# Distance products that share a PSUM bank, three steps' key loads moved into the attention, and five key buffers

### What does this kernel compute?

```
x = x + tanh(g_xattn[0]) * align(ctx_1024, layernorm(x))      # dynamic time warping
x = x + tanh(g_ffn[0])   * block(layernorm(x))                # causal attention, 8 experts, top 2
x = x + tanh(g_xattn[1]) * cross(layernorm(x), ctx_1024, mask, Wq, Wk, Wv, Wo)
x = x + tanh(g_ffn[1])   * fp4_ffn(layernorm(x))

def align(small, large):                                      # per batch: 1024 rows, 512 columns
    D[i, j] = sqrt(max(|small_i|^2 + |large_j|^2 - 2 small_i . large_j, 0))
    R[i, j] = D[i, j] + min(R[i-1, j], R[i, j-1], R[i-1, j-1])
    path    = backtrack R from the last corner to the first
    out[j]  = sum of small_i over the (i, j) on the path
```

### What was edited?

In `dtw_costs` the products of a slab are grouped so that a bank of 512 columns holds as many as fit: 10, 8, 6, 5, 4 and 4 for the six widths, 40 groups in all. `tiles(g)` makes all products of a group side by side in one bank, and one `close(g)` adds the norms to all of them, with a moving operand that repeats the slab's norms. A bank is free again when every product of the group four before has been taken. Two groups are made ahead of the sums of squares and a third behind them, then three are closed. VectorE's and ScalarE's instructions read a column range of a bank, and wait for a group. In `backtrack` there are five key buffers. In `CrossHeads` the loads of steps 1 to 3 move from `load_first` to the head of `load`.

```diff
-KEEP = 3
+KEEP = 5
 ...
+        groups, place = [], {}
+        for q, (a, z) in enumerate(cuts):
+            per = 512 // (z - a)
+            for k0 in range(0, RB, per):
+                ks = range(k0, min(k0 + per, RB))
+                for k in ks:
+                    place[q * RB + k] = (len(groups), (k - k0) * (z - a))
+                groups.append((q, ks))
+        first_of = [q * RB + ks[0] for q, ks in groups]
 ...
-                    if n >= 4 + RB:
-                        pe.wait_ge(rectified, n - 3 - RB)
-                    elif n >= 4:
-                        pe.wait_ge(clipped, n - 3)
+                    if g >= 4:
+
+                        n = first_of[g - 3]
+                        if n > RB:
+                            pe.wait_ge(rectified, n - RB)
+                        else:
+                            pe.wait_ge(clipped, n)
 ...
-                    nc.tensor.matmul(ps[n % 4][:, 0:z - a], share[:, :], rows_j[:, a:z], start=False,
-                                     stop=True).then_inc(prod, 1)
+                    nc.tensor.matmul(ps[g % 4][:, 0:len(ks) * (z - a)], share[:, :],
+                                     ap_of(row, 0, [row.ap[0], [0, len(ks)], [1, z - a]]), start=False, stop=True,
+                                     skip_group_check=True).then_inc(prod, 1)
 
-                for n in range(4):
-                    tiles(n)
+                tiles(0)
+                tiles(1)
 ...
                 last.then_inc(normed, 1)
+                tiles(2)
                 pe.wait_ge(told, 16)
                 pe.wait_ge(jnormed, 1)
-                for n in range(4):
-                    close(n)
-                for n in range(4, len(cuts) * RB):
-                    tiles(n)
-                    close(n)
+                for g in range(3):
+                    close(g)
+                for g in range(3, len(groups)):
+                    tiles(g)
+                    close(g)
 ...
-                    act.wait_ge(prod, n + 1)
+                    g, c = place[n]
+                    act.wait_ge(prod, g + 1)
 ...
-        for p in range(1, NG):
-            self.load_step(sp, p)
-
     def load(self, sp):
         n2 = self.units
+        for p in range(1, NG):
+            self.load_step(sp, p)
```

More of the change, by code:

```diff
@@ L343, in _, with tiles, close @@
             def _(pe):
-                def tiles(n):
-                    (a, z), k = cuts[n // RB], n % RB
-                    if n >= 4 + RB:
-                        pe.wait_ge(rectified, n - 3 - RB)
-                    elif n >= 4:
-                        pe.wait_ge(clipped, n - 3)
[L351 to L358, removed]
-                    nc.tensor.matmul(ps[n % 4][:, 0:z - a], share[:, :], rows_j[:, a:z], start=False,
-                                     stop=True).then_inc(prod, 1)
-                for n in range(4):
-                    tiles(n)
+                def tiles(g):
+                    q, ks = groups[g]
+                    a, z = cuts[q]
+                    if g >= 4:
[4 more added lines that the diff above has]
+                            pe.wait_ge(clipped, n)
+                    for k in ks:
+                        c = place[q * RB + k][1]
+                        for h in range(DH):
+                            for b in range(B):
+                                nc.tensor.matmul(ps[g % 4][32 * b:32 * b + 32, c:c + z - a], ctxT[:, b, h, k:PADI:RB],
+                                                 xnT[:, h, b * S + a:b * S + z], start=(h == 0 and k == ks[0]), stop=False,
+                                                 tile_position=(0, 32 * b), skip_group_check=True)
+                def close(g):
+                    q, ks = groups[g]
+                    a, z = cuts[q]
+                    row = rows_j[:, a:z]
+                    nc.tensor.matmul(ps[g % 4][:, 0:len(ks) * (z - a)], share[:, :],
[3 more added lines that the diff above has]
+                tiles(1)
                 for b in range(B):
@@ L396, in _ @@
                 for k in range(RB):
-                    dve.wait_ge(prod, k + 1)
-                    nc.vector.tensor_scalar(stage[0][:, 0:WIDTHS[0], k], ps[k % 4][:, 0:WIDTHS[0]], norms[:, k:k + 1], 0.0, ALU.add,
+                    g, c = place[k]
+                    dve.wait_ge(prod, g + 1)
+                    nc.vector.tensor_scalar(stage[0][:, 0:WIDTHS[0], k], ps[g % 4][:, c:c + WIDTHS[0]], norms[:, k:k + 1], 0.0, ALU.add,
                                             ALU.max).then_inc(clipped, 1)
@@ L496, in rectify @@
                                 act.wait_ge(stored[j], 16)
-                    nc.scalar.activation(stage[q % 2][:, 0:z - a, k], ps[n % 4][:, 0:z - a], ACT.Relu,
+                    nc.scalar.activation(stage[q % 2][:, 0:z - a, k], ps[g % 4][:, c:c + z - a], ACT.Relu,
                                          bias=norms[:, k:k + 1]).then_inc(rectified, 1)
@@ L1914, in load_first, with load @@
                      ones[:, 0:NH * self.keys].bitcast(BF16)).then_inc(self.came, 16)
+    def load(self, sp):
+        n2 = self.units
         for p in range(1, NG):
             self.load_step(sp, p)
-    def load(self, sp):
-        n2 = self.units
         for p in range(NG, STEPS):
```

### What does the profiler show before the change?

How to read it: one execution, slowest core, us unless ns; L and a number is a source line. 1 busy time by engine, 2 the same in 40 slices (tenths; PEclk the granted TensorE clock), 3 DMA queues, 4 the chain that set the end, 5 groups by cost and what they waited for, 6 DMA issues and landing times. The chain is left out here.

```text
span 2556.8 us, 37341 instructions
## 1 busy us (share of the span) xinstructions
PE 1810.9 (71%) x12012; PEld 1047.7 (41%) x12076; DVE 1589.8 (62%) x6659; ACT 961.8 (38%) x1796; POOL 264.1 (10%) x239
## 2 busy tenths in 40 slices
PE   6999830394727888852596950699999999814875
PEld 3776520142625555442264640334343343313553
DVE  4479999898657888731010112767767777266984
ACT  1355432352004666620110200256666666512331
POOL 2000000000000000004000022000000000034652
PEclk8555555697868999975798985699999999956997
DMA  3011110234010000002505016222222220010000
GB/s 118 28 59 55 60 59 26 65 130 154 2 63 9 2 10 10 2 17 102 177 17 181 25 47 138 55 55 42 35 62 42 42 42 1 1 34 1 1 0 33
DMA packets 92069, 127.89 MB, mean 50 GB/s; under 512 B 11624, under 2 KB 69410, under 8 KB 90750
## 3 DMA queue, kind: packets, MB, share of 16 engines
q1 hardware_dynamic: 74196, 95.99, 13.6%
q10 hardware_dynamic: 14640, 22.28, 2.5%
q0 software_dynamic: 3072, 7.53, 1.0%
HBM read 85.41 MB, written 41.24 MB: 50 GB/s over the span
## 5 line engine op out<-in xcount | busy, mean ns | idle before, releaser
L1195 DVE CUSTOM_DVE_ANT_0 xam_junk<-xam_s,xa_mask_q 128x512 bf16<-128x512 f32 x512 | 339.6, 690 | 151.0 <-PE xam_s L1100 150.0
L1268 ACT ACTIVATE xam_exp<-xam_s 128x512 f32<-128x512 f32 x512 | 301.4, 598 | 184.9 <-PE xam_s L1134 129.6
L1100 PE MATMUL xam_s<-xa_kT,xa_qT 96*128 96x512 bf16 x512 | 201.5, 396 | 16.5 <-DVE xam_max L1195 13.1
L1131 PE MATMUL xam_s<-xa_qT,xa_kT 99*128 99x512 bf16 x512 | 196.7, 384 | 9.1 <-ACT xam_exp L1268 8.9
L1134 PE MATMUL xam_s<-xa_mask_k,identb 128*128 128x512 bf16 x452 | 172.2, 381 | 0.0
L353 PE MATMUL ps_d<-xnT,ctxT 128*32 128x112 f32 (+4 forms) x3168 | 158.0, 348 | 10.0 <-ACT stage L497 8.8
L430 DVE TENSOR_TENSOR_SCAN cost<-m,cost,dist_chunk 128x33 f32<-128x33 f32 x576 | 164.2, 285 | 0.2 <-issue 0.2
L1195 DVE CUSTOM_DVE_ANT_0 l0m_junk<-l0m_s,l_tri_q 128x128 bf16<-128x128 f32 (+3 forms) x256 | 118.7, 488 | 43.0 <-PE l0m_s L1100 40.3
L359 PE MATMUL ps_d<-rows_j,share 4*128 4x112 f32 (+4 forms) x396 | 140.6, 456 | 0.8 <-ACT rows_j L469 0.8
L1717 PE MATMUL ex_up<-ex_xT,ex_w 128*128 128x512 f32 x256 | 121.3, 634 | 25.6 <-DVE ex_xT L1749 13.4
L1147 PE MATMUL xam_o<-xam_exp,xa_vt 128*32 128x512 f32 x1024 | 137.2, 605 | 0.0
(11 more groups left out here) (329 smaller groups left out, 3601.7 us busy)
## 6 DMA issues: line engine op xcount, KB each, us to landing
xa_kT<-keys_d SPq DMA_DIRECT2D x96, 128.0 KB, 4.6
dist_chunk<-dist SPq DMA_DIRECT2D x36, 264.0 KB
values_d<-kv_values SPq DMA_DIRECT2D x16, 512.0 KB, 2.7
ex_w<-L_ffn_W ACTq DMA_DIRECT2D x8, 1024.0 KB, 18.8
ex_w<-L_ffn_W SPq DMA_DIRECT2D x8, 1024.0 KB, 16.2
xa_mask<-mask_BxSxS_ik SPq DMA_DIRECT2D x4, 2048.0 KB, 11.6
xa_vt<-values_d SPq DMA_DIRECT2D x16, 512.0 KB, 6.6
keys_d<-kv_keys SPq DMA_DIRECT2D x16, 384.0 KB, 2.5
```

Source lines behind the costliest of these rows:

```text
L1100: nc.tensor.matmul(ps1[n % 2][:, 0:w], qT[0:STK, slot(g, h), qt * P:(qt + 1) * P], kT[0:STK, slot(g, h), f * 512:f * 512 + w], start=True, ...
L1131: nc.tensor.matmul(o[:, q0:512], kT[:, slot(g, h), kt * P:(kt + 1) * P], qT[:, slot(g, h), q0:512], start=True, stop=False)
L1195: nc.vector.tensor_tensor_reduce(junk[:, n % NJ, 0:w], ps1[n % 2][:, 0:w], heads.bias_q(g, qt, f), 1.0, NEG * 4, ALU.add, ALU.max, mx[:, g ...
L1268: nc.scalar.activation(ebuf[at % NE][:, q0:512], ps2[at % 2][:, q0:512], ACT.Exp).then_inc(exped, 1)
```

### How long did it take before?

| what | us |
|---|---|
| median of 3 runs (2555.08 to 2559.41) | 2556.68 |
| the profiled execution | 2558.81 |
| its span, first to last instruction | 2556.8 |
| TensorE busy in the span | 1810.9 |
| VectorE busy in the span | 1589.8 |
| ScalarE busy in the span | 961.8 |

### Did it help?

Change in run time: -2.7%.

The changed kernel takes 2486.57 us (median of 4 runs, 2485.65 to 2486.78), the kernel before 2555.88 in runs beside it: a ratio of 0.973, 95% interval 0.9717 to 0.9742, or 69.3 us less. The forecast was 2490. The profiled execution takes 2485.65 us, with a span of 2483.6 (before: 2556.8).

What follows compares the result with a forecast made beforehand. TensorE was taken to bound the first slab's stage, VectorE the scan. 16.4 + 23.0 + 8.2 + 20.1 = 67.7 us off 2558.8 gave 2491.1, 2.1 less against the median, rounded to 2490; range 2483 to 2497.

Steps and rivals of the forecast that it cites:

- Start of the distances: First slab in `dtw_costs`: fewer closing products let the store go out at 80.6 instead of 97.01, 16.4 us less.
- Inside the loop: Cost scan: TensorE running ahead in four banks removes VectorE's waits for chunks and ScalarE, 23.0 us less.
- The first rival: Distances and scan: TensorE's clock stays at the half level from 67.7 us on, giving 2500 us; chance 0.26.
- Key buffers: Backtracking: five buffers end ScalarE's waits for key writes and VectorE's wait at the end, 8.2 us less.
- Key loads: Start of the cross-attention: 21 loads leave SP's queue ahead of the layer norm, which starts 20.1 us earlier.
- The second rival: Backtracking or cross-attention: key edits covered only in part, late writes or crowded loads, 2498 to 2508 us; chance 0.13.
- The third: Distances and scan: tiles hold TensorE, waiting for whole groups costs the saving, both first terms go, 2529 us; chance 0.06.
- The fourth: Cross-attention meets TensorE at the half level and stays there, slower: 2614 us with 128 units; chance 0.05.

Runs made afterwards that it cites:

- a_group: The kernel before with the shared banks alone (three key buffers, key loads in the first block): 2511.79 us, ratio 0.9836.
- e_mix: The changed kernel with each closing product of the later slabs directly behind its own tiles, banks and signals still shared: 2508.94 us, ratio 0.982.
- b_each: The changed kernel with a closing product for every product (198 instead of 40), in shared banks signalled once a group: 2492.52 us, ratio 0.9764.
- b_order: The changed kernel with the sums of squares ahead of the second and third group of tiles: 2486.79 us, ratio 0.9737.
- d_keep4: The changed kernel with four key buffers for five: 2484.58 us, ratio 0.9732.
- c_again: The changed kernel once more, on the chip of the next three runs: 2486.13 us, ratio 0.974.
- b_ones: The changed kernel with the load of ones also moved to the head of the attention's own list: 2481.85 us, ratio 0.9728.
- b_both: The changed kernel with sums of squares ahead of the second group and the load of ones in the attention: 2481.41 us, ratio 0.9724.

### Why was the prediction right, and where its reasons were not?

The sum was 67.7 us; the stages gave 68.9 and the medians 69.3. No rival came true.

- *Start of the distances: 16.4 forecast, 17.9 measured.* The terms held: closing products of 0.89 us for 1.0, clips of 0.18 for 0.20. The first clip came 16.9 us after the first tile (17.8 forecast), the store 23.4 (24.8). The small error is in these sizes. The fall of the level for 3.4 us cost nothing: a_group, at 1.00 from 68.4 to 79, needs 31.6 us for its distances, the changed kernel 31.4.
- *Inside the loop: 23.0 forecast, 23.2 measured, for a reason that was half wrong.* The step that fails is "TensorE may now fill four banks, up to 32 products, ahead of ScalarE", where the room was to take the waits away. e_mix has that room and keeps them: the scan takes 369.2 us, for 369.7 before. What held is the condition beside it, "at the full level a group of eight 64-column tiles takes about 3.9 us": a group takes 3.23, and b_each, with eight closing products for one, still only 4.10. The second store went out 15.6 us after the scan's start (16.7 forecast). Fewer closing products were not needed in the loop; tiles in rows (eight in the second slab) were.
- *The clock.* The first rival took the lower level of the earlier trace rows for lasting. It lasts for tiles and small products in turn, shown again by e_mix; with tiles in a row the level came back after 3.4 us. The first rival's price was too high besides: at 0.50 b_order makes a group of eight in 82.44 - 76.86 = 5.58 us, for about 7 there, and 33 products in 23 (an estimate from these rows), which is still less than the 28.9 of three chunks. The Trainium skill (TensorE: Matmul & The Clock Gate, part 1, on the clock gate) says that sustained matmul activity lifts the level: after the change the trace agrees (1.00 from 76.4 to 107.2), in e_mix, by the profile's busy time, it doesn't (0.50 with TensorE busy for 32.60 of 32.60 us).
- *Key buffers: 8.2 forecast, 8.1 measured.* The working had a write lacking 2.1 us of passes of 3.39, by which one buffer more is enough; the forecast took two as given. d_keep4 bears the working out. That forecast and measured agree to 0.1 us is in part luck: both start from the wait of one trace, 8.22, where two other executions with three buffers waited 6.36 and 4.86, and alone the buffers gave 4.6 by the medians.
- *Key loads: 20.1 forecast, 19.7 measured.* The cover held: TensorE's first products wait for no load, and the rest of the program takes 949.6 us for 950.6. The issues took half of the 20 us allowed. What is late next, which the prediction didn't say here, is SP's issue of the ones, 4.81 us here and 3.29 in c_again.
- *The second rival* named key writes that still wait, or a wait of step 1: neither is in the trace. *The third* is out by its own sign, chunk waits in the loop. *The fourth*: the cross-attention ran its stretch of score products (`xam_s`) as long as before (1555.8 to 2146.9 is 591.1 us; 591.8 before).

### What carries over to other kernels?

Where a stage alternates large and small products on TensorE and shows the lower level with a full engine, change the order (several of one kind, then several of the other) before counting instructions: here the same products went from 1.20 to 0.51 us each, by the order and the level together. A buffer that is waited for needs only the shortfall of one write, read from the trace, so work out how many passes it lacks instead of adding to be safe. Where a queue's last issue holds up a stage, moving it away makes the next one the bound: here the load of ones, whose move gave 4.3 us by the medians.

### What did the runs show of the hardware that was not expected?

- In two stretches the granted level followed the order of the instructions, not TensorE's busy share: 0.50 at 32.60 of 32.60 us busy (e_mix), 1.00 at 31.64 of 34.10 us (b_each), with the same products. The order costs something beside the clock: at 0.50 a product of 96 columns takes 1.47 us in turn and 1.16 in rows. But the order alone doesn't decide the level: the same list at the start kept 1.00 in a_group (68.4 to 79) and had 0.50 from 73.0 to 76.4 in the changed kernel. What does stays open.
- In the dense stretch after the change TensorE pauses with no wait ("issue"): 1.08 us at 58.86, 0.62 at 83.22, then 0.27 at 86.94, 0.22 at 91.22 and 0.28 at 95.22. From 83.22 on there are 128 matmul records between one pause and the next (86 + 2 + 40, then 88 + 2 + 16 + 2 + 20, then 76 + 2 + 50), each with its weight load. From 52 to 107 us, with 1491 matmuls and 1489 weight loads, the profile's DMA queue of kind "instruction" moved 11 packets, one for some 270 of them; for which engine it doesn't say. So the pauses may be waits for code; no run tried it.
- One issue on SP took 2.46 (b_order) to 4.81 us directly behind the first step's seven loads, and 0.27 us when it was made some 20 us after them (b_ones, b_both).
